# New order of the prologue of a transformer layer: layer norm in halves, masks by DMA, folded mean weights, part of down inside the first units

## The edit

The layer norm is computed in two halves of eight tiles, each with its own square root. TensorE's order becomes: transposes and projections of the first half, then of the second, then the MLP tiles with the two shared tiles of chunks 0 and 1 first. The second large weight load moves to another queue, behind the third load of x. The selection is no longer spread by matmul but by DMA from `selT` into bf16 masks in SBUF that lie in attention buffers 7 and 2; the second masks overwrite the remainders, so they are issued after the last part. The mean weight of each hidden row no longer multiplies the tile but the rows of `down_sb`. GpSimd's two passes for the parts are interleaved by chunk; the wait for all parts before attention becomes a wait for those of chunk 0, and the rest are awaited later. Gate and up use three banks each instead of two. The down product of chunk 2 from its second tile on, and all of chunk 3's, stand inside the first seven units.

```diff
+        masks = [ex[:, i, :].bitcast(BF16).rearrange("p (t n) -> p t n", n=S // 2) for i in (7, 2)]
+        GATE_BANK, UP_BANK = (2, 3, 0), (5, 4, 1)
+        SHARED = HT - 1
+        TILES = [(0, SHARED), (1, SHARED)] + [(c, p) for c in range(2) for p in range(SHARED)] + \
+                [(c, p) for c in range(2, 4) for p in range(HT)]
...
+            def spread_masks(half):
+
+                cols = slice(1024 * half, 1024 * half + 1024)
+                sp.wait_ge(s_selc, 2 * half + 2)
+                for p in range(SHARED):
+                    sp.dma_start(masks[half][:, p, :],
+                                 selT[2 * p:2 * p + 2, cols].unsqueeze(1).broadcast_to([2, I, S // 2])
+                                 ).then_inc(s_mk[half], 16)
+
+            spread_masks(0)
+            for c in range(4):
+                parts_out(c)
+
+            sp.wait_ge(s_p2, 8)
+            spread_masks(1)
...
+            sp.wait_ge(s_vs, 16)
+            sp.wait_ge(s_wk[0], 16 * PARTS)
+            sp.wait_ge(s_wq[0], 16 * PARTS)
+            two_tiles(0, 0, True)
+            for c in range(1, 4):
                 sp.wait_ge(s_wk[c], 16 * PARTS)
                 sp.wait_ge(s_wq[c], 16 * PARTS)
...
+            for n, (c, p) in enumerate(TILES):
                 act.wait_ge(s_gate, n + 1)
+                wait(act, s_g2, n - 1)
+                act.activation(silu[:, n % 2, :], bank[GATE_BANK[n % 3]], ACT.Silu).then_inc(s_silu, 1)
+                if n < 2:
+                    act.wait_ge(s_selT, 1)
+                    selection(2 * n)
+                    selection(2 * n + 1)
+                if 3 <= n < 9:
+                    second_part(n - 1)
+                if n == 5:
+                    act.wait_ge(s_wc, 1)
+                    act.wait_ge(s_wm, 32)
+                    for i in range(SHARED):
+                        act.mul(down_sb[:, i, :], down_sb[:, i, :], weight_of[:, i:i + 1]
+                                ).then_inc(s_fold, 1)
...
+                dve.tensor_tensor(dst, silu[:, n % 2, :], bank[UP_BANK[n % 3]], ALU.mult).then_inc(s_g2, 1)
+                if p < SHARED:
+                    routed_tiles[0] += 1
+                    dve.wait_ge(s_g2, n + 1)
+                    dve.wait_ge(s_mk[c // 2], 16 * SHARED)
+                    dve.tensor_tensor(hid[:, c % 2, p, :], gu[:, r % 2, :],
+                                      masks[c // 2][:, p, 512 * (c % 2):512 * (c % 2) + 512], ALU.mult
+                                      ).then_inc(s_h, 1)
...
+            pe.wait_ge(s_silu, len(TILES))
+            pe.wait_ge(s_g2, len(TILES))
             own_scores(0, 0, 0, 0, 0)
             scores(0, 2)
             scores(0, 3).then_inc(s_sc, 1)
             own_scores(0, 0, 1, 0, 0)
-
-            down(3)
-            pe.wait_ge(s_base, 4)
+            down_ready(2)
+            down_tile(2, 0)
+
+
+            def mlp_rest(u):
+
+                if u == 3:
+                    down_ready(3)
+                c, t = divmod(u + 1, 4)
+                down_tile(2 + c, t)
...
                 if filling:
                     context(past, k, False, qb, pair, (1, 2))
+                if isinstance(u, int) and u < CTX_LAG:
+                    mlp_rest(u)
```

More of the change, by code:

```diff
@@ L41 @@
 TT = S // P
-C_Q, C_K, C_V, C_O = 0, D, 2 * D, 3 * D
-C_R = 4 * D
-C_G = C_R + E
+C_Q, C_K, C_V, C_R = 0, D, 2 * D, 3 * D
+C_O = C_R + E
+C_G = C_O + D
 C_U = C_G + HT * P
@@ L164, in layer_kernel @@
         s_gate = sem("gate_ready")
-        s_um = sem("up_and_mask_ready")
+        s_um = sem("up_ready")
+        s_mk = [sem(f"masks_spread{i}") for i in range(2)]
+        s_fold = sem("mean_weights_folded")
+        s_wc = sem("weights_per_hidden_row_copied")
         s_silu = sem("silu_ready")
@@ L198, in layer_kernel @@
         s_out = sem("output_written")
-        CONSTS = 7 + E
+        CONSTS = 6 + E
         def wait(eng, s, value):
@@ L239, in pair_of, with tiles_through @@
             return t[:, (k // 2) % 2].rearrange("p k n -> p (k n)")
[L241 to L247, removed]
+        QK_BANK = {(0, 0): 2, (0, 1): 3, (1, 0): 4, (1, 1): 5, (2, 0): 6, (2, 1): 2, (3, 0): 3, (3, 1): 4}
+        V_BANK = (5, 6, 0, 1)
+        LOGITS, SELT, SMALL = 7, 7, 6
+        GATE_BANK, UP_BANK = (2, 3, 0), (5, 4, 1)
+        DOWN_BANK = (7, 6, 7, 7)
+        SHARED = HT - 1
+        TILES = [(0, SHARED), (1, SHARED)] + [(c, p) for c in range(2) for p in range(SHARED)] + \
+                [(c, p) for c in range(2, 4) for p in range(HT)]
+        def tiles_through(c):
+            last = max(n for n, (cc, _) in enumerate(TILES) if cc == c)
+            return last + 1, sum(p < SHARED for _, p in TILES[:last + 1])
         def exists(u, low=0):
@@ L283, in _, with parts_out @@
                              ).then_inc(s_x[c], 16)
+            sp.wait_ge(s_x[2], 16)
+            sp.dma_start(w_sb[:, C_G:C_ALL], w_in[:, C_G:C_ALL]).then_inc(s_wm, 16)
             sp.dma_start(down_sb[:, :, :], down_in).then_inc(s_wm, 16)
-            for c in range(4):
+            def parts_out(c):
                 for parts, dram, s, n in ((k_parts, k_parts_dram, s_wk, 2 * c + 1),
@@ L388, in _, with remainders @@
             pool.memset(v_pad[:, :, :, :, :], 0.0).then_inc(s_vz, 1)
-            for c in range(4):
+            def remainders(c):
                 for n, (f, parts) in enumerate(((kf, k_parts), (qf, q_parts))):
@@ L395, in _, with last_parts @@
                                        ).then_inc(s_r0, 1)
-            for c in range(4):
+            def last_parts(c):
                 for n, parts in enumerate((k_parts, q_parts)):
@@ L402, in _ @@
                                        ).then_inc(s_p2, 1)
+            remainders(0)
             pool.wait_ge(s_xn, 4)
@@ L408, in _ @@
                                ).then_inc(s_xbo, 1)
+            pool.wait_ge(s_sel, 1)
+            last_parts(0)
+            for c in range(1, 4):
+                remainders(c)
+                last_parts(c)
             def newton_product(k, count):
@@ L459, in _, with std, transposed, first_parts @@
             act.dma_start(rows_sb[:, :], rows_in.partition_broadcast(P)).then_inc(s_rows, 16)
[L460 to L467, removed]
-                act.wait_ge(s_xT, c + 1)
[L469 to L477, removed]
+            def std(half):
+                act.wait_ge(s_var, half + 1)
+                act.activation(ln_t[:, 1, 8 * half:8 * half + 8], ln_t[:, 0, 8 * half:8 * half + 8],
+                               ACT.Sqrt).then_inc(s_std, 1)
+            def transposed(c):
+                act.wait_ge(s_xT, c + 1)
+                act.copy(xnT[:, 512 * c:512 * c + 512], bank[c % 2]).then_inc(s_xnT, 1)
+            def first_parts(c):
                 for n, (f, parts, col) in enumerate(((kf, k_parts, 1), (qf, q_parts, 0))):
@@ L484, in _, with second_part @@
                     act.copy(parts[:, 0, sl], f[:, sl]).then_inc(s_p0, 1)
[L486 to L491, removed]
-                act.wait_ge(s_gate, n + 1)
[L493 to L500, removed]
+            def second_part(i):
+                c, parts = i // 2, (k_parts, q_parts)[i % 2]
+                sl = slice(512 * c, 512 * c + 512)
+                act.wait_ge(s_r0, i + 1)
+                act.copy(parts[:, 1, sl], rest[:, i % 2, sl]).then_inc(s_p1, 1)
@@ new lines, in selection @@
+            def selection(c):
+                act.activation(selT[:, 512 * c:512 * c + 512], bank[SELT][32 * c:32 * c + E], ACT.Identity,
+                               scale=-1.0).then_inc(s_selc, 1)
+            std(0)
+            transposed(0)
+            transposed(1)
+            std(1)
+            act.preload_act_table_set("natural_log_exp_and_others")
+            act.wait_ge(s_wa, 32)
+            first_parts(0)
+            transposed(2)
+            transposed(3)
+            second_part(0)
@@ new lines, in _ @@
+            second_part(1)
+            act.wait_ge(s_lb, 1)
+            act.activation(rt[:, 1], rt[:, 0], ACT.Exp, scale=-1.0).then_inc(s_le, 1)
+            for c in range(1, 4):
+                first_parts(c)
+            act.preload_act_table_set("silu_and_others")
+            for n, (c, p) in enumerate(TILES):
+                act.wait_ge(s_gate, n + 1)
+                wait(act, s_g2, n - 1)
[12 more added lines that the diff above has]
+                                ).then_inc(s_fold, 1)
@@ L537, in step @@
                 wait(act, s_pv, u - EBUF + 1)
+                if isinstance(u, int) and u == 4:
+                    for c in range(4):
+                        act.wait_ge(s_wk[c], 16 * PARTS)
+                        act.wait_ge(s_wq[c], 16 * PARTS)
                 act.wait_ge(s_sub2, u + 1)
@@ L578, in note @@
                 ins.then_inc(s_dve, 1)
[L581 to L601, removed]
+            for half in range(2):
+                tiles = range(8 * half, 8 * half + 8)
+                h = slice(8 * half, 8 * half + 8)
+                for t in tiles:
```

(247 more changed lines are left out.)

23 lines of the change are left out of this document (4 added, 19 removed).

## The program it belongs to

```python
xn = layernorm(x)                                        # x: (2048, 128)
Q, K, V = heads(xn @ Wq.T + bq), heads(xn @ Wk.T + bk), heads(xn @ Wv.T + bv)
attn = softmax(Q @ K.T / sqrt(8), axis=heads)            # over the 16 heads, per (query, key)
a = merge(attn @ V) @ Wo.T + bo
s = sigmoid(xn @ gate_w.T + lb_bias)                     # (2048, 8)
topw, topi = top_k(s, 2); topw /= topw.sum(-1) + 1e-8
for e in range(8):
    m = topi == e; sel = m.any(-1)
    wmean = (topw * m).sum() / max(m.sum(), 1)           # one scalar for each expert
    moe += where(sel, (silu(xn @ eg[e].T) * (xn @ eu[e].T)) @ ed[e].T * wmean, 0)
moe += (silu(xn @ sg.T) * (xn @ su.T)) @ sd.T            # shared expert, 128 hidden rows
out = x + a + moe
```

## Baseline

| what | value |
|---|---|
| median of 3 runs | 1278.11 us |
| the profiled execution's own time | 1276.91 us |
| its span in the profile | 1275.0 us |
| mean granted TensorE clock | 0.986 of full |
| busy, PE (matmul) | 1226.7 us, 96% |
| busy, DVE | 1186.0 us, 93% |
| busy, POOL | 1141.9 us, 90% |
| busy, ACT | 866.3 us, 68% |
| busy, PEld (weight load) | 795.7 us, 62% |

### Its profile

The page is one execution under the profiler, slowest core; times in us unless marked ns, Lnnn a source line. Parts: engine busy times, 40 slices in busy tenths (PEclk is TensorE's granted clock), DMA queues, the critical chain, the costliest instruction groups (busy, mean ns, idle before and its releaser), DMA issues. The chain is left out here.

```text
span 1275.0 us, 38949 instructions
## 1 busy us (share of the span) xinstructions
PE 1226.7 (96%) x15776; PEld 795.7 (62%) x15776; DVE 1186.0 (93%) x654; ACT 866.3 (68%) x1977; POOL 1141.9 (90%) x809
## 2 busy tenths in 40 slices
PE   4998899999999999999998999999999999999995
PEld 3456566666666666666665666666666666666664
DVE  4544899999999999999998999999999999999996
ACT  2523777777777677777775777777777677777772
POOL 3423999999999999999997999999999999999995
PEclk8899999999999999999998999999999999999998
DMA  2230010000011010000011010000011010000000
GB/s 77 61 99 16 17 37 35 34 29 25 35 45 63 30 34 35 35 33 28 26 50 53 25 45 35 33 28 26 35 41 67 24 40 35 35 33 29 26 28 18
DMA packets 32980, 47.76 MB, mean 37 GB/s; under 512 B 14368, under 2 KB 18592, under 8 KB 32928
## 3 DMA queue, kind: packets, MB, share of 16 engines
q1 hardware_dynamic: 32352, 45.95, 10.5%
q10 hardware_dynamic: 576, 1.06, 0.3%
HBM read 26.03 MB, written 4.19 MB: 24 GB/s over the span
## 5 line engine op out<-in xcount | busy, mean ns | idle before, releaser
L436 POOL TENSOR_TENSOR hid<-ex 128x1024 f32<-128x1024 f32 x256 | 603.5, 2357 | 60.7 <-ACT ex L545 59.0
L696 DVE TENSOR_REDUCE mx<-scores 128x128 bf16<-128x2048 f32 x256 | 584.2, 2282 | 18.6 <-PE scores L838 18.6
L704 DVE TENSOR_TENSOR ex<-ex,normalizers 128x2048 f32<-128x2048 f32 x251 | 571.2, 2276 | 3.1 <-ACT normalizers L516 3.1
L894 PE MATMUL context_bank<-ex,v_st 128*32 128x128 f32 x8192 | 379.6, 283 | 5.8 <-DVE ex L711 5.8
L441 POOL TENSOR_TENSOR hid<-hid 128x512 f32<-128x512 f32 x256 | 327.2, 1278 | 20.1
L838 PE MATMUL scores<-q_st,k_st 72*128 72x128 bf16 x4096 | 327.0, 222 | 2.6 <-ACT ex L539 0.9
L838 PEld LDWEIGHTS scores<-q_st,k_st 72*128 72x128 bf16 x4096 | 232.6, 98 | 113.4 <-issue 91.7
L905 PE MATMUL normalizers<-hid,ident 128*128 128x128 f32 x2048 | 297.3, 288 | 3.7 <-POOL hid L441 2.6
L894 PEld LDWEIGHTS context_bank<-ex,v_st 128*32 128x32 f32 x8192 | 179.2, 109 | 167.0 <-issue 105.4
L905 PEld LDWEIGHTS normalizers<-hid,ident 128*128 128x128 f32 x2048 | 249.1, 192 | 53.3 <-issue 48.2
L868 PE MATMUL scores<-mx,neg_ident 128*128 128x512 bf16 x1024 | 266.4, 383 | 12.1 <-DVE mx L696 8.0
(11 more groups left out here) (114 smaller groups left out, 304.2 us busy)
## 6 DMA issues: line engine op xcount, KB each, us to landing
k_st<-k_parts SPq DMA_DIRECT2D x64, 288.0 KB
v_st<-v_pad SPq DMA_DIRECT2D x64, 256.0 KB, 2.4
q_st<-q_parts SPq DMA_DIRECT2D x48, 96.0 KB
k_parts<-ex SPq DMA_DIRECT2D x12, 128.0 KB, 2.2
q_parts<-ex SPq DMA_DIRECT2D x12, 128.0 KB, 2.2
x_sb<-x SPq DMA_DIRECT2D x4, 256.0 KB, 6.2
out<-hid SPq DMA_DIRECT2D x4, 256.0 KB, 2.6
w_sb<-w ACTq DMA_DIRECT2D x1, 640.0 KB, 7.6
```

The source lines that it names most:

```text
L436: pool.tensor_tensor(sum2[:, j % 2, :], e[:, 0:1024], e[:, 1024:2048], ALU.add).then_inc(s_pair, 1)
L696: dve.tensor_reduce(mx[:, par, :], all_heads(par), AX.X, ALU.max).then_inc(s_m, 1)
L704: dve.tensor_tensor(e, e, r, ALU.mult).then_inc(s_p, 1)
L894: ins = pe.matmul(ps_c[32 * jj:32 * jj + 32, P * s:P * s + P], v_st[:, (k // QS) % 2, h, :], ex[:, k % EBUF, P * h:P * h + P], start=False ...
```

## A guess before measuring

TensorE was taken to set the pace before the first attention unit. Unit 0 would start at 87 us, 24 us earlier; seven units give back 5 us, netting 19 us: 1259 us, between 1251 and 1268.

## On the chip

Slower: a run takes 4.8% more time than it did.

The changed kernel takes 1338.75 us (median of six executions, 1332.01 to 1339.09) against 1277.88 us before: slower by 4.8%, ratio 1.0484, interval 1.0461 to 1.0507. The profiled execution took 1332.01 us, the quickest of the six, with a span of 1330.1 us; its mean granted clock was 0.963.

The account below looks back on a forecast made before the run.

Parts of the forecast that it names:

- the sum: Before unit 0: from the third tile's gate at 36 us, tiles, downs, mask wait, half clock, first scores; unit 0 at 87 us.
- the wait until the first masks have gone through ScalarE, the queue and the transfer: Before unit 0, after eighteen tiles and two downs: waiting for the first masks costs about 5 us.
- The strongest way to slower: Products wait for masks twice, TensorE loses full clock, 36 tile matmuls cost 1 us more each; about 1295 us; slower 0.04.
- The selection was forecast at 33 us: Before the MLP tiles: the selection is ready at 33 us instead of 36.4.
- the third tile's gate at 36 us: On TensorE after the selection: the third tile's gate matmul comes at 36 us, where the sum begins.
- A tile was forecast at 1.75 us: MLP tiles before unit 0: eighteen tiles at 1.75 us each, 31.5 us, against 2.23 us a routed tile before.
- The down tiles inside the first seven units: Between each unit's scores and the next shift: a down tile of 1.1 us gives back 0.7 us a unit, 5 us.
- its two terms for the masks: Before unit 0: about 5 us waiting for the first masks and about 4 us of half clock after that wait.
- TensorE had little to do in the layer norm: Layer norm and selection: TensorE has room there for two shared tiles and half of the projections.

## Review

### Why the prediction was wrong

The prediction was 1259 us, between 1251 and 1268, with 0.94 on faster. The kernel took 1338.75 us.

The main cause is the transfer of the masks. The sixteen mask matmuls were replaced by copies that read each selection row 64 times out of SBUF, and the rows of all eight experts lie in eight neighbouring partitions. Read from there, the copies move about 25 GB/s, one half's 1.05 MB takes 42 us, and VectorE waits 39.9 and 42.2 us at the first masked product of either half. With the transfers the kernel is 60.9 us slower than the kernel before. Without them (the products multiply by zeros, so the routed experts' part is left out) it takes 1253.22 us, 23.1 us faster. In the profiles the maximum of the second unit starts at 171.33 us with the transfers and at 88.95 us without: 82.4 us, and the two waits are 82.1.

The reading side is shown to set that rate. With the same rows in the same partitions two, three and sixteen DMA engines gave 24 to 29 GB/s nearly throughout and 1338.75, 1326.39 and 1324.35 us. The same copies read from DRAM ran at 200 GB/s and more and gave 1264.37 us. With four copies of each row, four engines moved 97 GB/s from partitions 8 apart and 30 GB/s, at first, from neighbouring ones (1270.97 and 1296.17 us). The Trainium skill has a reason for this in "SBUF — State Buffer", section "Door 1: The DMA port swizzle": DMA bandwidth depends on how many of the 16 SBUF ports the partitions reach; partitions 0 to 3 share one port, and a port has about 27 GB/s. The trace agrees with the one-port figure (24 to 29 GB/s; each transfer read one or two rows, out of the same four partitions). For four ports the page has some 109 GB/s; the 97 GB/s measured lie near it, but four engines moved them, so this run does not show which of the two was the limit. The Trainium skill's page "DMA: Bandwidth & Descriptors", in the section on why a DMA increments its semaphore by 16, has the number of engines follow from the size of the outermost dimension. The trace agrees (busy shares of 0.12 and 0.18 for two and three engines), but here that was not what limited.

The step that failed is the term of the sum "the wait until the first masks have gone through ScalarE, the queue and the transfer, about 5". It measured 39.9 us, and the wait for the second masks, which the sum put at nothing, 42.2 us. No row stood behind the 5 us. The profile page of the kernel before has a transfer of the same 256 KB within SBUF, 2.4 us from issue to landing, but that one reads all 128 partitions:

```profile
v_st<-v_pad SPq DMA_DIRECT2D x64, 256.0 KB, 2.4
```

The strongest way to slower, which the prediction put at 1295 us, named both waits for masks but priced only the clock behind them, at 36 us. The clock was a small part, by an estimate from these rows 2 to 3 us behind each wait. After the first wait a gate matmul took 2.08 us at 83.94 us and was back at 1.02 us at 89.86 us; after the second a down product took 6.67 us, against 4.63 in the kernel without masks:

```profile
83.94 2.08 PE L924 MATMUL scores<-xnT,w_sb 128*128 128x512 f32 x2
...
89.86 1.02 PE L924 MATMUL scores<-xnT,w_sb 128*128 128x512 f32 x2
...
149.35 6.67 PE L899 MATMUL normalizers<-down_sb,hid 128*128 128x128 f32 x40
```

Of the other steps some held and some did not:

- The selection was forecast at 33 us and came at 31.3; the third tile's gate at 36 us, and it came at 35.3. A tile was forecast at 1.75 us and took 1.72.
- The down tiles inside the first seven units were priced at 0.7 us a unit, 5 us. The maxima of units 2 and 3 are 4.49 us apart (175.68 and 180.17) where the kernel before has 4.35 (a maximum of 2.29 and a wait of 2.06), so a unit gives back some 0.15 us, about 1 us in all. TensorE had more room there than was forecast.
- Without its two terms for the masks (5 us, and 4 us of half clock) the sum starts unit 0 at 78 us and ends at 1250 us. The kernel without masks takes 1253.22 us, but this nearness is partly luck: unit 0's shift starts there at 86.50 us, 8.5 us later than the sum has it, and the units give back 4 us less than forecast. The sum leaves out unit 0's maximum (2.29 us, 84.15 to 86.44), which its shift has to wait for. Nor does it have TensorE's wait of 3.24 us for the routing sums behind the third tile, and the half clock after it (the fourth tile's gate takes 1.99 us).
- TensorE had little to do in the layer norm, as the prediction says (3.19 us busy in the first 20), but not while the selection was computed: it was busy for 19.2 of the next 20 us, in which the selection falls.

So the change around the masks gains 23.1 us where these terms promised 28. With the rows taken from DRAM, the whole of it takes 1264.37 us against 1276.17 before, ratio 0.9911 (0.9881 to 0.9941). That is 11 us above the kernel without masks; the two waits that are left, 4.7 and 9.1 us, are more than that.

### What to carry to other kernels

Price a DMA by where it reads, not by its bytes alone. Here a broadcast of single rows out of neighbouring SBUF partitions ran at about 25 GB/s, with two, three or sixteen engines. With the rows put in DRAM first it ran at 200 GB/s and more, and from four copies 8 partitions apart at 97. When a change moves work from an engine to a DMA, look in the trace for a transfer of the same source pattern, not of the same size, and if there is none, give the term a wide range. A transfer that everything waits for also holds the issue queue for those behind it: here the first parts of the keys were issued at 56.03 us, and at 36.50 us without the mask transfers.

### What the runs showed of the hardware

The busy share of the DMA engines said nothing about the rate when their source was the limit: 0.97 of sixteen engines at 29 GB/s while they copied single rows out of SBUF, 1.02 at 226 GB/s from DRAM, 0.12 at 25 GB/s with two engines on the same rows. Read the GB/s beside it.

In these runs what the copies read decided their rate. The same number of engines, copies and bytes moved 97 GB/s from partitions 8 apart and 30 GB/s, at first, from neighbouring ones.
